# Three transposes of a hybrid block in TensorE's transpose mode, with a buffer of their own for B and C

## The chip, the cores and the metric

The kernel runs on one core of a Trainium2 chip. Inputs and weights come from HBM, and the output goes back to HBM. The metric is the device time of one execution in microseconds; a profiled execution is one such run, recorded by the hardware profiler. Engines are named as in the profile: PE (TensorE matmul), PEld (TensorE weight load), DVE (VectorE), ACT (ScalarE), POOL (GpSimd), SP (the queue of the DMAs).

## The reference

The input is x, 16 images of 64 channels and 32 x 32 positions. Three layers follow one another.

1. Cross attention between the two images of a pair, after a group norm: four heads, 1024 queries and 1024 keys. `softmax(q.T @ k / 8)` is applied to the values of the other image; then an output projection and the residual.
2. A state-space layer (Mamba with chunks) on layer-normed tokens, forward and backward, added to the residual. It projects each token to z, to x, B and C (128, 32 and 32 numbers) and to one dt for each of four heads; x, B and C pass a causal convolution of four taps and a Silu. With the running decay of `dA = dt * A` a head computes `y[l] = sum over s <= l of (C[l].B[s]) * exp(sum of dA from s+1 to l) * dt[s] * x[s]`, plus `D * x`; then a gate with `silu(z)`, an RMS norm and an output projection.
3. A mixture of eight experts, two for each token, added to the residual.

All of it is in float32, and the result must match it closely.

## The kernel before

The three layers are three phases, written as one order of instructions for each engine, with semaphores between them. No planner is at work: an engine does its list in order.

**Attention (`attention_phase`).** Eight pairs of images, eight units of 512 queries by two heads in each. For every unit the row maxima are found first (VectorE `tensor_reduce` of scores into `half_max`, then `row_max`, [128 queries, 2 heads, 64 columns], of which 4 columns hold numbers). TensorE turns `row_max` (`max_transposed`, line 978): for each of two heads a plain matmul with `row_max` as the weights and the identity as the moving operand writes 64 rows of the buffer `wide`. VectorE makes `neg_max` of it (line 647), which goes into the next unit's scores. `wide` is one buffer that many uses take in turn (`take`).

**The state-space layer (`mamba_phase`).** 32 units w: eight pairs, two directions, two images each. A unit has eight steps, chunks of 128 tokens. TensorE's list for each w is, in this order: `project(w+1)` (z in two halves, then the token projections in four groups `tok`, lines 1310 to 1318), `transpose_scaled_c(w)` (line 1327), in some units the means of a layer norm (`ln_mean`, line 1288), `updates(w, 0)` (1392), `seg(w, 1)` (1338, four uses), `own_tokens(w, 0)` (1406, 1410), in even units the output products `finish` (1431; ms and po for two halves), `transpose_bc(w+1)` (1351), `from_state(w, 0)` (1422), `decays` (1361), `updates(w, 1)`, `own_tokens(w, 1)`, `end_sums` (1369), `c_times_b` (1378), `from_state(w, 1)`, the variances `ln_var` in the norm units, and `seg(w+1, 0)`.

Most of these write one of five PSUM banks, which are taken in strict turn: `mamba_uses` lists the uses in TensorE's order, and `take` waits until the use five places earlier has been read. ScalarE reads a z or tok bank in `gates` (lines 1497 to 1505, which ends with the load of another activation table), scaled C in `keep_scaled_c` (1537), B and C in `keep_bc` (1521, 1522); then come `softplus` (1510, 1512) and `high_part` (1517), `ln_square` in norm units (1479, 1480), and the exponentials of seg (1542). VectorE makes dt and dA (1618, 1621), da_low (1627), the states (1678, 1681), and `weights` (1665), which reads a seg bank and so frees it; `scaled_c` (1645) writes `c_tok`. POOL makes `da_mask` (1763), two products for each seg use, and x_dt (1749).

The two transposes: `transpose_scaled_c` turns `c_tok`, [128 tokens, 4 heads x 32], with four matmuls of 128 columns against the identity in each half. `transpose_bc` turns B and C of eight chunks, which lie in `x_bc` behind the 128 columns of x (192 columns for each chunk): 16 matmuls of 32 columns each, which write 32 rows of the bank each, so that B of chunks 0 to 3, B of chunks 4 to 7, C of 0 to 3 and C of 4 to 7 lie under one another.

**The experts (`moe_phase`)** are not touched. Line 1983 turns the gates there, in bfloat16, by a plain matmul against the identity.

Of the kernel before, what the change touches and what calls it, by code (L numbers as in the profile page):

```python
# [16 lines left out]
ACT = mybir.ActivationFunctionType  # L17
AX_X = mybir.AxisListType.X

P = 128  # L20
# [5 lines left out]
QB_U = HALF // P  # L26
GN_GROUP = 4
D_INNER, D_STATE, M_HEADS, HEADDIM, TAPS = 128, 32, 4, 32, 4
# [47 lines left out]
D_CONV = D_INNER + 2 * D_STATE  # L76
# [201 lines left out]
def attention_phase(k):  # L278
# [9 lines left out]
    with ExitStack() as tmp:  # L288
        def sb(name, shape, dt=F32):
            return tmp.enter_context(nc.sbuf_tensor(name, shape, dt))  # L290
# [38 lines left out]
        row_max = sb("row_max", [P, 2, C])  # L329
# [37 lines left out]
        s_full = sem("s_full")  # L367
# [40 lines left out]
        def head_rows(x):  # L408
            return slice(x * C, (x + 1) * C)
# [21 lines left out]
        with nc.Block() as block:  # L431
# [429 lines left out]
            def _(pe):  # L861
# [112 lines left out]
                def max_transposed(p, at, d):  # L974
                    ps = take(p, at, ("mt", d))
                    pe.wait_ge(s_max, p * UNITS + d + 1)
                    for x in range(2):
                        mm = pe.matmul(ps[head_rows(x), 0:P], row_max[:, x, :], k.const("ident"), start=True, stop=True)
                    mm.then_inc(s_full, 1)

                def fold_heads(p, q, at, m, use):
                    ps = take(p, at, use)
# [39 lines left out]
                for x in range(2):  # L1022
                    for g in range(2):
                        mm = pe.matmul(rows_ps[:, x, g * C:(g + 1) * C], w_vt[head_rows(x), g, :], w_o[head_rows(x), g, :],
                                       start=True, stop=True)
                    mm.then_inc(s_vo, 1)
                for m in range(2):
                    for b in range(2):
                        mm = pe.matmul(o_acc[m * C:(m + 1) * C, 0:1], w_o[:, b, :], b_v[:, b:b + 1], start=(b == 0), stop=(b == 1))
# [8 lines left out]
                for kind, half in PROJECT:  # L1038
                    src = h_cond[0] if kind == "q" else h_cond[1]
                    w = (w_q if kind == "q" else w_k)[:, 0, :]  # L1040
                    for x in range(2):
                        mm = pe.matmul(MADE[kind, half][head_rows(x), :], w[:, head_rows(x)], src[:, half_cols(half)],
                                       start=True, stop=True)
# [20 lines left out]
STEPS = BLK  # L1064
# [64 lines left out]
def mamba_phase(k, ctx):  # L1129
# [5 lines left out]
    with ExitStack() as tmp:  # L1135
        def sb(name, shape, dt=F32):
            return tmp.enter_context(nc.sbuf_tensor(name, shape, dt))
# [12 lines left out]
        ln_buf = sb("ln_buf", [P, N])  # L1150

        z_silu = sb("z_silu", [P, 2, N])
        x_bc = sb("x_bc", [P, 2, STEPS, D_CONV])
        b_chan = sb("b_chan", [2 * D_STATE, HALF])
        c_chan = sb("c_chan", [2 * D_STATE, HALF])
        dt_raw = sb("dt_raw", [P, 2, STEPS, M_HEADS])
# [9 lines left out]
        c_tok = sb("c_tok", [P, STEPS, M_HEADS, D_STATE])  # L1166
# [15 lines left out]
        upd = tmp.enter_context(nc.psum_tensor("upd", [P, QB_U, P], F32))  # L1182
# [3 lines left out]
        s_full = sem("m_full")  # L1186
# [35 lines left out]
        def read(use):  # L1222

            return s_read[AT[use] % BANKS], 1
# [12 lines left out]
        def first_chunk(w, h):  # L1237

            return min(chunk(w, h * QB_U), chunk(w, (h + 1) * QB_U - 1))

        def step_cols(c):
            return slice(c * P, (c + 1) * P)
# [4 lines left out]
        def quarter(q):  # L1247
            return slice(q * D_STATE, (q + 1) * D_STATE)
# [13 lines left out]
        with nc.Block() as block:  # L1262
# [11 lines left out]
            def _(pe):  # L1274
# [46 lines left out]
                def transpose_scaled_c(w):  # L1321

                    for h in range(2):
                        pe.wait_ge(s_ctok, w * 2 + h + 1)
                        ps = take(("ce", w, h))
                        for j in range(QB_U):
                            mm = pe.matmul(ps[:, step_cols(j)], c_tok[:, first_chunk(w, h) + j, :, :].rearrange("p h n -> p (h n)"),
                                           k.const("ident"), start=True, stop=True)
                        mm.then_inc(s_full, 1)

                def seg(w, half):
# [10 lines left out]
                def transpose_bc(v):  # L1342

                    buf = unit(v)[2]
                    for h in range(2):
                        wait_read(pe, ("tok", v, (h + 1) * len(TOK_GROUPS) // 2 - 1))
                    ps = take(("bc", v))
                    for j in range(QB_U):
                        for q in range(4):
                            at = D_INNER + q // 2 * D_STATE  # L1350
                            mm = pe.matmul(ps[quarter(q), step_cols(j)], x_bc[:, buf, q % 2 * QB_U + j, at:at + D_STATE],
                                           k.const("ident"), start=True, stop=True)
                    mm.then_inc(s_full, 1)

                def decays(v):
# [27 lines left out]
                def updates(w, half):  # L1383

                    buf = unit(w)[2]
                    if half == 0:
                        pe.wait_ge(s_xw, w + 1)
                    wait(pe, s_state, states_through(w, QB_U) if half else states_through(w, 0))
                    for s in range(half * QB_U, min((half + 1) * QB_U, STEPS - 1)):
                        c = chunk(w, s)  # L1390
                        for h in range(M_HEADS):
                            mm = pe.matmul(upd[quarter(h), s % QB_U, quarter(h)], x_bc[:, buf, c, D_INNER:D_INNER + D_STATE],
                                           x_w[:, buf, c, h, :], start=True, stop=True, skip_group_check=True)
                    mm.then_inc(s_upd, 1)

# [45 lines left out]
                for w in range(ALL_UNITS):  # L1441
                    v = w + 1
# [32 lines left out]
            def _(act):  # L1475
# [15 lines left out]
                def gates(v):  # L1491
                    buf = unit(v)[2]

                    wait(act, s_yg, (v - 1) * 2)
                    for h in range(2):
                        ps = full(act, ("z", v, h))
                        act.activation(z_silu[:, buf, half_cols(h)], ps[:, :], ACT.Silu).then_inc(*read(("z", v, h)))
                    for grp, chunks in enumerate(TOK_GROUPS):
                        ps = full(act, ("tok", v, grp))
                        cs = slice(chunks[0], chunks[-1] + 1)  # L1500
                        cols = ps[:, 0:len(chunks) * D_TOK].rearrange("p (c x) -> p c x", c=len(chunks))
                        act.activation(dt_raw[:, buf, cs, :], cols[:, :, D_CONV:D_TOK], ACT.Copy)
                        act.activation(x_bc[:, buf, cs, :], cols[:, :, 0:D_CONV], ACT.Silu).then_inc(*read(("tok", v, grp)))

                    act.preload_act_table_set(EXP_LN)

# [57 lines left out]
                for w in range(ALL_UNITS):  # L1564
                    v = w + 1
# [26 lines left out]
            def _(dve):  # L1592
# [46 lines left out]
                def scaled_c(v):  # L1639

                    buf = unit(v)[2]
                    for h in range(2):
                        cs = slice(first_chunk(v, h), first_chunk(v, h) + QB_U)
                        whole = [P, QB_U, M_HEADS, D_STATE]
                        dve.tensor_tensor(c_tok[:, cs, :, :],
                                          x_bc[:, buf, cs, D_INNER + D_STATE:D_CONV].unsqueeze(2).broadcast_to(whole),
                                          decay[:, buf, 1, cs, :].unsqueeze(3).broadcast_to(whole), ALU.mult).then_inc(s_ctok, 1)

                def decayed_x(v):
# [67 lines left out]
                for w in range(ALL_UNITS):  # L1717
                    v = w + 1
# [469 lines left out]
```

## Time and profile before

| what | value |
|---|---|
| median of 3 runs | 2457.36 us (2456.85 to 2662.66) |
| profiled execution, its own time | 2456.89 us |
| its span | 2455.1 us |
| PE busy | 2354.7 us, 96% of the span |
| PEld busy | 1382.5 us, 56% |
| DVE busy | 1625.1 us, 66% |
| ACT busy | 1303.6 us, 53% |
| POOL busy | 1764.6 us, 72% |
| mean granted TensorE clock | 0.987 |

Busy time is the time in which at least one instruction of an engine was running. Matmuls overlap one another, so the busy time of a group of them can be far below their number times the mean duration; the mean is the length of one, and the busy time over the number tells how far apart they come. The span is from the first to the last instruction; the time of the execution has 1.8 us around it. Attention takes the first 1430 us or so of the span, the state-space layer the next 870, the experts the rest.

### The profile page before, as it was taken

What the parts mean: (1) busy time and instruction counts of PE and PEld (TensorE: products, weight loads), DVE (VectorE), ACT (ScalarE), POOL (GpSimd) and SP (SyncE); (2) the same over time, 40 slices, a digit from 0 to 9 for tenths busy, and PEclk for the clock granted to TensorE, in tenths of its full rate; (3) what the DMA queues carried; (4) which work ended last, traced back from release to release, by engine and by line L of the source; (5) the groups of instructions that cost most, each with busy time, mean ns of one, the idle gap of its engine ahead of it and who ended that gap; (6) DMA issues with size and microseconds to landing.
All of it is one profiled execution on the core that took longest, in us unless ns stands there. A gap on an engine that the chain in (4) does not pass through costs nothing. (4 is left out here: it accounts for less than half of the span.)

```text
span 2455.1 us, 50560 instructions
## 1 busy us (share of the span) xinstructions
PE 2354.7 (96%) x20804; PEld 1382.5 (56%) x20804; DVE 1625.1 (66%) x2106; ACT 1303.6 (53%) x2046; POOL 1764.6 (72%) x1101
## 2 busy tenths in 40 slices
PE   6999999999999999999999889999999999999798
PEld 3545545545445444454445437778777787777432
DVE  5776666666666666666766835767667676676677
ACT  3545555555555555455555445666666666666321
POOL 3777777777777777777777758778787787877332
PEclk9999999999999999999999989999999999999899
DMA  4000000000000000000000000000000000000011
GB/s 115 1 9 1 1 9 1 1 10 1 1 10 1 10 1 1 9 1 1 9 1 1 1 15 2 10 2 11 10 2 11 2 10 11 2 11 2 10 35 35
DMA packets 7509, 23.21 MB, mean 9 GB/s; under 512 B 1520, under 2 KB 1520, under 8 KB 7280
## 3 DMA queue, kind: packets, MB, share of 16 engines
q1 hardware_dynamic: 6992, 18.66, 3.2%
q8 instruction: 166, 2.72, 0.5%
q10 hardware_dynamic: 288, 1.32, 0.2%
q14 instruction: 63, 0.52, 0.1%
HBM read 11.58 MB, written 4.19 MB: 6 GB/s over the span
## 5 line engine op out<-in xcount | busy, mean ns | idle before, releaser
L479 POOL TENSOR_TENSOR sums<-sums,prob 128x1024 f32<-128x1024 f32 x384 | 922.6, 2403 | 266.9 <-ACT prob L508 235.5
L636 DVE TENSOR_REDUCE half_max<-rows 128x2 f32<-128x1024 f32 x508 | 621.8, 1224 | 354.3 <-PE rows L924 352.7
L508 ACT ACTIVATE prob<-scores 128x1024 f32<-128x1024 f32 x512 | 497.6, 1024 | 410.6 <-PE scores L948 403.6
L963 PE MATMUL o_acc<-prob,v_keys 128*64 128x512 f32 x2048 | 487.4, 597 | 0.0
L1763 POOL TENSOR_TENSOR da_mask<-consts,da_high 128x512 fp32r<-128x512 f32 x256 | 287.8, 1124 | 190.7 <-DVE da_low L1627 132.5
L1763 POOL TENSOR_TENSOR da_mask<-consts,da_low 128x512 fp32r<-128x512 f32 x256 | 308.8, 1206 | 0.0
L963 PEld LDWEIGHTS o_acc<-prob,v_keys 128*64 128x64 f32 x2048 | 142.3, 137 | 256.5 <-issue 230.7
L924 PE MATMUL rows<-k_hi,q_hi 64*128 64x512 f32 x1016 | 232.8, 454 | 25.2 <-DVE half_max L636 25.1
L924 PEld LDWEIGHTS rows<-k_hi,q_hi 64*128 64x128 f32 x1016 | 95.4, 184 | 218.7 <-issue 151.6
L479 POOL TENSOR_TENSOR sums<-prob 128x1024 f32<-128x1024 f32 x64 | 151.5, 2367 | 88.4 <-ACT prob L508 88.3
L1317 PE MATMUL bank<-w_tok,taps 128*128 128x196 f32 x1024 | 205.0, 339 | 0.0
L948 PE MATMUL scores<-q_hi,k_lo 64*128 64x512 f32 x1024 | 203.0, 393 | 0.0
L944 PE MATMUL scores<-neg_max,a_pick 64*128 64x512 f32 x1024 | 202.3, 391 | 0.0
L948 PE MATMUL scores<-q_lo,k_hi 64*128 64x512 f32 x1024 | 201.3, 389 | 0.0
L948 PE MATMUL scores<-q_hi,k_hi 64*128 64x512 f32 x1024 | 201.1, 389 | 0.0
L1665 DVE TENSOR_TENSOR weights<-bank,g 128x512 f32<-128x512 f32 x256 | 159.0, 682 | 56.3 <-ACT bank L1542 55.7
L1317 PEld LDWEIGHTS bank<-w_tok,taps 128*128 128x128 f32 x1024 | 163.4, 192 | 41.1 <-DVE weights L1665 22.7
L1542 ACT ACTIVATE bank<-bank 128x512 f32<-128x512 f32 x256 | 132.4, 580 | 63.7 <-PE bank L1338 62.9
L1338 PE MATMUL bank<-da_mask,strict 128*128 128x512 f32 x512 | 146.4, 422 | 6.9 <-ACT xc L1480 4.4
L895 PE MATMUL wide<-h_cond,attention_weights 128*64 128x512 f32 x496 | 134.7, 622 | 0.1
L549 ACT ACTIVATE o_log<-wide 128x512 f32<-128x512 f32 x64 | 38.4, 600 | 143.3 <-PE wide L971 143.3
L1338 PEld LDWEIGHTS bank<-da_mask,strict 128*128 128x128 f32 x512 | 92.3, 192 | 37.4 <-issue 15.6
(248 smaller groups left out, 3623.0 us busy)
## 6 DMA issues: line engine op xcount, KB each, us to landing
taps<-taps SPq DMA_DIRECT2D x16, 256.0 KB, 2.9
out_dram<-X SPq DMA_DIRECT2D x32, 128.0 KB, 2.4
X<-in_x_dram SPq DMA_DIRECT2D x6, 512.0 KB, 10.1
h_cond<-in_L_conv_q_cond_dram SPq DMA_DIRECT2D x16, 128.0 KB, 2.9
X<-in_x_dram SPq DMA_DIRECT2D x4, 256.0 KB, 4.4
h_cond<-in_L_conv_k_a_cond_dram SPq DMA_DIRECT2D x8, 128.0 KB, 2.8
h_cond<-in_L_conv_k_b_cond_dram SPq DMA_DIRECT2D x8, 128.0 KB, 3.0
mamba_weights<-in_w_mamba_dram SPq DMA_DIRECT2D x1, 977.0 KB, 16.1
```

The source lines that it names most:

```text
L479: pool.tensor_tensor(sums[:, u % 2, :, :], so_far, prob[:, t % RING, :, :], ALU.add).then_inc(s_sum, 1)
L508: act.activation(prob[:, t % RING, :, :], scores[t % 2][:, :, :], ACT.Exp, scale=float(C) ** -0.5).then_inc(s_exp, 1)
L636: dve.tensor_reduce(half_max[:, u % 2, :, i // 2, i % 2], rows_at(p, r)[:, :, :], AX_X, ALU.max).then_inc(s_rows_free, 1)
L895: mm = pe.matmul(ps[head_rows(x), :], w[:, head_rows(x)], src[:, half_cols(half)], start=True, stop=True)
L924: mm = pe.matmul(rows_at(p, r)[:, x, :], q_hi[rows, group % 2, start:start + P], k_hi[rows, group % 2, half_cols(kh)], start=True, stop=True)
L944: pe.matmul(scores[t % 2][:, x, :], pick[rows, :], neg_max[rows, u % 2, :], start=True, stop=False)
L948: mm = pe.matmul(scores[t % 2][:, x, :], left[rows, g, keys], right[rows, g, queries], start=False, stop=right is q_lo)
L963: mm = pe.matmul(o_acc[head_rows(x), :], v_keys[:, 1 - m, b, h * C:(h + 1) * C], prob[:, t % RING, x, :], start=(b == 0), stop=(b == STEPS ...
L1317: pe.matmul(dst, src(TAP_SHIFT[d][ab], c * P, P), w_tok[:, d, ab, :], start=(ab == 0), stop=False)
L1338: mm = pe.matmul(ps[:, :], strict[:, d, :], da_mask[:, n % RING_D, part, :, :].rearrange("p h l -> p (h l)"), start=(part == 0), stop=(par ...
L1665: dve.tensor_tensor(weights[:, n % RING_W, :, :], bank(("seg", w, s))[:, :].rearrange("p (h l) -> p h l", h=M_HEADS), g[:, buf, step_cols( ...
L1763: mask = pool.tensor_tensor(da_mask[:, n % RING_D, part, :, :], mask_incl(d).unsqueeze(1).broadcast_to([P, M_HEADS, P]), da.unsqueeze(2).b ...
```

## The change

`row_max`, scaled C and B with C are turned by `pe.transpose`, a matmul with the transpose flag set: the data is the weights, the identity is the moving operand, at the full width of 128 columns. For `row_max` one call takes the place of two, for scaled C each call is replaced by one, for B and C four calls take the place of 16. For that, B and C move out of `x_bc` into a buffer of their own, `bc_tok`, in which for each j of 0 to 3 the 128 columns are B of chunk j, B of chunk j + 4, C of chunk j and C of chunk j + 4. ScalarE writes the Silu of a token group by two instructions instead of one, and the reads of B (in `updates`) and of C (in `scaled_c`) go to `bc_tok`.

```diff
@@ max_transposed
-                    for x in range(2):
-                        mm = pe.matmul(ps[head_rows(x), 0:P], row_max[:, x, :], k.const("ident"), start=True, stop=True)
-                    mm.then_inc(s_full, 1)
+                    pe.transpose(ps[:, 0:P], row_max[:, :, :].rearrange("p x c -> p (x c)"), k.const("ident")).then_inc(s_full, 1)
@@ buffers of mamba_phase
-        x_bc = sb("x_bc", [P, 2, STEPS, D_CONV])
+        x_bc = sb("x_bc", [P, 2, STEPS, D_INNER])
+        bc_tok = sb("bc_tok", [P, 2, QB_U, 2, 2, D_STATE])
@@ transpose_scaled_c
-                            mm = pe.matmul(ps[:, step_cols(j)], c_tok[:, first_chunk(w, h) + j, :, :].rearrange("p h n -> p (h n)"),
-                                           k.const("ident"), start=True, stop=True)
+                            mm = pe.transpose(ps[:, step_cols(j)], c_tok[:, first_chunk(w, h) + j, :, :].rearrange("p h n -> p (h n)"),
+                                              k.const("ident"))
@@ transpose_bc
                     for j in range(QB_U):
-                        for q in range(4):
-                            at = D_INNER + q // 2 * D_STATE
-                            mm = pe.matmul(ps[quarter(q), step_cols(j)], x_bc[:, buf, q % 2 * QB_U + j, at:at + D_STATE],
-                                           k.const("ident"), start=True, stop=True)
+                        mm = pe.transpose(ps[:, step_cols(j)], bc_tok[:, buf, j, :, :, :].rearrange("p b q n -> p (b q n)"),
+                                          k.const("ident"))
@@ updates
-                            mm = pe.matmul(upd[quarter(h), s % QB_U, quarter(h)], x_bc[:, buf, c, D_INNER:D_INNER + D_STATE],
+                            mm = pe.matmul(upd[quarter(h), s % QB_U, quarter(h)], bc_tok[:, buf, c % QB_U, 0, c // QB_U, :],
@@ gates (ScalarE)
-                        act.activation(x_bc[:, buf, cs, :], cols[:, :, 0:D_CONV], ACT.Silu).then_inc(*read(("tok", v, grp)))
+                        act.activation(x_bc[:, buf, cs, :], cols[:, :, 0:D_INNER], ACT.Silu)
+                        j, q = chunks[0] % QB_U, chunks[0] // QB_U
+                        act.activation(bc_tok[:, buf, j:j + len(chunks), :, q, :],
+                                       cols[:, :, D_INNER:D_CONV].rearrange("p c (b n) -> p c b n", b=2),
+                                       ACT.Silu).then_inc(*read(("tok", v, grp)))
@@ scaled_c (VectorE)
-                                          x_bc[:, buf, cs, D_INNER + D_STATE:D_CONV].unsqueeze(2).broadcast_to(whole),
+                                          bc_tok[:, buf, :, 1, first_chunk(v, h) // QB_U, :].unsqueeze(2).broadcast_to(whole),
```

## Rows read from the trace of the kernel before

**Rows 1.** Busy time by stretch: us of stretch, then busy and count of each engine, granted clock.
```profile
0.00:1427.00 1427.00, 1383.09 (x8652) 688.86 (x8654) 942.38 (x979) 730.40 (x889) 1053.69 (x448) 0.99 0.03 8
1466.70:2300.00 833.30, 812.39 (x11052) 635.00 (x11052) 555.08 (x923) 525.55 (x1096) 636.86 (x544) 0.99 0.03 7
```

**Rows 2.** Groups by line and shape, whole span: out<-in, count | busy us, mean ns.
```profile
L1327 PE MATMUL bank<-consts,c_tok 128*128 128x128 f32 x512 | 63.2, 277 | 0.0
L1327 PEld LDWEIGHTS bank<-consts,c_tok 128*128 128x128 f32 x512 | 59.7, 192 | 2.3 <-issue 0.2
L1351 PE MATMUL bank<-consts,x_bc 128*32 128x128 f32 x1024 | 34.2, 274 | 0.7 <-issue 0.7
L978 PE MATMUL wide<-consts,row_max 128*64 128x128 f32 x256 | 26.8, 288 | 2.1 <-DVE row_max L640 2.1
L1983 PE MATMUL e_route<-ident,gate_parts 128*64 128x128 bf16 x64 | 3.5, 236 | 4.3 <-DVE gate_parts L1935 4.2
```

**Rows 3.** Order of time, unit w = 11: start, us, engine, line, count, idle before.
```profile
1773.45 0.18 ACT L1502 ACTIVATE dt_raw<-bank 128x8 f32<-128x8 f32 x1
1773.51 0.51 ACT L1503 ACTIVATE x_bc<-bank 128x384 f32<-128x384 f32 x1
...
1775.00 1.87 PEld L1327 LDWEIGHTS bank<-consts,c_tok 128*128 128x128 f32 x16
...
1775.28 0.18 ACT L1502 ACTIVATE dt_raw<-bank 128x8 f32<-128x8 f32 x1 [0.36 <-PE bank L1318]
...
1775.86 1.28 ACT L1505 ACT_TABLE_LOAD   x1
...
1777.15 1.09 ACT L1537 ACTIVATE c_e<-bank 128x512 f32<-128x512 f32 x2
...
1779.73 1.04 POOL L1763 TENSOR_TENSOR da_mask<-consts,da_high 128x512 fp32r<-128x512 f32 x1 [4.24 <-DVE da_low L1627]
...
1781.08 0.89 PEld L1351 LDWEIGHTS bank<-consts,x_bc 128*32 128x32 f32 x32
1781.15 2.48 DVE L1665 TENSOR_TENSOR weights<-bank,g 128x512 f32<-128x512 f32 x4
...
1782.17 0.74 PEld L1422 LDWEIGHTS y_ps<-c_e,state 128*128 128x128 f32 x6 [0.20 <-issue]
...
1782.83 0.53 PEld L1361 LDWEIGHTS bank<-d_a,consts 128*128 128x128 f32 x4
...
1787.52 2.09 PE L1338 MATMUL bank<-da_mask,strict 128*128 128x512 f32 x8
1787.71 1.92 POOL L1749 TENSOR_TENSOR x_dt<-x_bc,dt 128x1024 f32<-128x1024 f32 x1
```

**Rows 4.** Order of time, unit w = 10, and a row of the waits (us, times, longest).
```profile
1748.52 1.87 PEld L1327 LDWEIGHTS bank<-consts,c_tok 128*128 128x128 f32 x16
...
1754.68 2.47 DVE L1665 TENSOR_TENSOR weights<-bank,g 128x512 f32<-128x512 f32 x4
...
1755.41 0.14 PEld L1431 LDWEIGHTS bank<-y_gated,w_out 128*64 128x64 f32 x2 [0.37 <-DVE weights L1665]
1755.76 1.03 PE L1431 MATMUL bank<-y_gated,w_out 128*64 128x512 f32 x4
...
PEld bank L1431 <- DVE weights L1665: 8.7, 26, 0.4
```

**Rows 5.** Order of time, unit w = 9, and a row of the waits.
```profile
1726.62 0.59 ACT L1480 ACTIVATE xc<-bank 128x512 f32<-128x512 f32 x1
...
1727.36 0.71 PE L1338 MATMUL bank<-da_mask,strict 128*128 128x512 f32 x2 [0.48 <-ACT xc L1480]
...
PE bank L1338 <- ACT xc L1480: 4.4, 9, 0.5
```

**Rows 6.** Order of time around one turn of the row maxima.
```profile
807.58 0.44 PE L978 MATMUL wide<-consts,row_max 128*64 128x128 f32 x4
807.95 0.18 PEld L924 LDWEIGHTS rows<-k_hi,q_hi 64*128 64x128 f32 x2 [0.17 <-issue]
```

## The prediction

> **What bounds the kernel now.** I read the busy times by stretch first, then TensorE's groups by shape, then the order of time inside units of the middle stage, then the waits. The stretches [rows 1] show TensorE busy for 812 of 833 us in the stage that holds most of the change (32 units of work, called w), at a granted clock of 0.99, so at the upper level (2.4 GHz), with POOL at 637 us next. In the first stage it is busy for 1383 of 1427 us. TensorE sets the pace in both, so what is taken off its queue comes off the time, unless the next wait on that queue was about to end anyway. That is the question here.
>
> **What the change takes off TensorE.** [rows 2] give the three transposes as they stand. Scaled C: 32 x 2 x 4 = 256 calls leave 512 matmul records, two for each float32 call, against 64 records for 64 calls of the bfloat16 transpose in line 1983. They take 63.2 us, 1.98 us for each unit: a record every 123 ns, a load every 117 ns (59.7 us over 512). B and C: 512 calls, 1024 records, 34.2 us, 1.07 us for each unit, four narrow column groups side by side. Row maxima: 128 calls, 256 records, 26.8 us for 64 uses.
>
> No transpose mode is in this trace. That it makes one load and one matmul of each call is my choice: a bfloat16 call already has one pair, with 55 ns of matmul (3.5 us over 64), and a transpose multiplies nothing that would have to be split into parts. Then the load of 128 float32 columns binds, 117 ns each. Bounds: below, the 55 ns of the matmul alone; above, two pairs as now, 2 x 123 = 246 ns; and beyond that 192 + 275 = 467 ns, a load and a matmul one after the other. I take 117 ns, since all three still load 128 columns each.
>
> The Trainium skill (TensorE: Matmul & The Clock Gate, Terms) calls transpose mode four times faster for float32. It also says (same page, Part 4: PE-mode transpose) that a transpose took about 275 ns inside a kernel. Read as a spacing, that would leave nothing of the gain. The trace here has about that as the length of one record of line 1327, while the next one starts 123 ns later; so I read it as a length.
>
> - Scaled C: 8 x 0.117 = 0.94, with its tail 1.0 us. Gain 0.98 us a unit.
> - B and C: now 1.09 us, from 1781.08 to 1782.17 [rows 3]. After: 4 x 0.117 = 0.47, and about 0.16 for the change from narrow to full width, which comes ahead of the transposes now and not behind them (the 0.20 us of idle loads ahead of line 1422 [rows 3] is that change today). 0.63 us, gain 0.46.
> - Row maxima: now 0.37 us, 807.58 to 807.95 [rows 6], of which 0.17 is the idle ahead of the next load. After: one load and one matmul, 0.17, and that idle: 0.34, gain 0.03. Bounds: with the load hidden 0.15 gained; with a second idle of 0.17, since the neighbours ahead are 64 columns wide and it no longer is, 0.14 lost. I take 0.03, 2 us over 64 uses, in the middle.
>
> The Trainium skill (TensorEngine Tiling (Array Packing), Key Properties) says that a change of tiling mode drains TensorE. By that rule the row maxima would take the lower bound, a loss of 9 us in all; the 0.17 us of idle [rows 6] agrees with a drain of that size.
>
> On the queue alone: 32 x (0.98 + 0.46) + 2 = 48 us.
>
> **What the gain meets.** The middle stage has five PSUM banks in strict turn: a use waits until the use five places earlier was read. Let T be the start of the scaled-C transposes, right behind the last token projection. From T a chain runs beside TensorE: ScalarE reads the last projection (it waited 0.36 us for it), loads a table (1.28 us), keeps scaled C (1.09 us) and does softplus; VectorE makes dt and dA; ScalarE its high part; VectorE the low part, four states, and then the weights, which free the banks of the second half's seg uses. None of it waits for more of the transposes in line 1327 than there is time for in the table load; so it stays where it is, and TensorE, arriving up to 0.98 us earlier, meets it. Three kinds of unit:
>
> - Plain, 9 units (w = 0, 29 and w mod 4 = 3 but the last). T = 1775.00. The decay sums take the bank of seg 4, which VectorE reads from 1781.15 for 0.62 us, till 1781.77; they began at 1782.83 [rows 3]. Without a wait they would now begin at 1781.39. They wait till about 1781.85. Gain 0.98, not 1.44.
> - Finishing, 13 units (w even, 2 to 26). T = 1748.52. The second output product already waits 0.37 us for that read (from 1754.68) and loads at 1755.41 [rows 4]. Its matmuls came at 1755.76 and could come at 1754.78; but they come 0.14 (the load) after the release, at 1755.61 with the delay below. Gain 0.15, then 0.46 of B and C: 0.61. The waits show that hidden wait 26 times, two in each of these units.
> - Norm, 9 units (w mod 4 = 1 up to 25, and 28, 30). The last seg takes the bank of the first mean, which ScalarE copies after softplus, from 1726.62 for 0.59 us; TensorE already idles 0.48 us for it, 9 times in all [rows 5]. All of scaled C's gain goes into that wait; 0.46 of B and C is left, less the delay below: 0.40.
>
> **The added work.** ScalarE's Silu of 384 columns becomes one of 256 and one of 128, 128 more instructions. A short one (8 columns) lasts 0.18 us, but the next one starts 0.06 us later (1773.45, 1773.51 [rows 3]). I take 0.06 each; upper bound 0.18. Three of the four in a unit fit into the 0.36 us of waiting for the last projection (3 x 0.06 = 0.18; at 0.18 each they overrun it by 0.18). The fourth delays the chain: by 0.06 us, at the upper bound by 0.36. Behind it on ScalarE stand the table load, scaled C and softplus, and on VectorE dt; the 0.06 is in the gains above. POOL gets its da_low 0.06 us later and has the fourth mask pair done by 1787.77 (eight products from 1779.73, x_dt begins at 1787.71), while TensorE, whose seg moves from 1787.52 to 1786.54, wants it six of eight records in (2.09 us), some 1.5 us, at 1788.04 [rows 3]. That is 0.27 us to spare in plain units, so this cover is thin. Reads with another stride (states, scaled C, x_dt) move the same elements by as many instructions; nothing for them. No DMA is touched.
>
> **Sum.** 9 x 0.98 + 13 x 0.61 + 9 x 0.40 = 20.4; the last unit's scaled C, near the end, 0.98, and the first unit's B and C 0.46: 22 us. With 2 us of the first stage, 24 us. The profiled execution took 2456.9 us (span 2455.1), 0.5 below the median of 2457.4, so the sum may be set against either: **2433 us**, 1.0% less. Its own range is 2417 (the maxima 8 better; B and C at 55 ns, 32 x 4 x 0.062 = 8 better) to 2444 (the maxima at their loss).
>
> **Rivals.** (a) *All 48 us arrive*: 2409 us. For it: TensorE is busy 97% of the stage. Against it: the waits [rows 4, 5], which already stand where the gain would come. It needs the chain from T to be shorter than I read it. 0.14.
> (b) *The mode doesn't shorten a transpose*: two pairs each, 246 ns. 12 x 0.246 + 0.16 = 3.11 us a unit against 3.05, and 64 x 0.05: 2457 to 2462 us. For it: two records for every plain float32 call of the trace. Or one pair each, but as far apart as a record is long now, 277 ns [rows 2]: 2476. 0.14 for both.
> (c) *The added activations cost what they last*, and the chain is late by 0.36 us in each unit: 32 x 0.30 = 10 us back, 2443. 0.09.
> (d) *Slower*: a load and its matmul don't overlap in this mode, 467 ns each. 12 x 0.467 + 0.16 = 5.76 us against 3.05, 2.7 us over 32 units, less 0.5 in 9 of them, and 64 x 0.27: 99 us, **2556 us**. For it: no row shows transposes of this mode overlapping. Against it: the loads of [rows 2] overlap in their plain form. It decides from about 345 ns for a transpose on: 448 of them then cost 49 us more than now. 0.05.
>
> **The numbers.** Forecast 2433 with 0.58. 2% is 49 us, about what a measurement can tell here: faster by more, below 2408, holds about half of (a) and the last of the forecast's lower tail, 0.13; slower, above 2506, is (d) alone, 0.05; between, 0.82. The range reaches to (a) with its tail and to (b) at 246 ns: 2403 to 2462.
>
> **What would show it.** One record for each transpose (256 at line 1327's place, 128 for B and C) about 117 ns apart; scaled C at 1.0 us a unit, B and C at 0.5 to 0.65. Decay sums in plain units that now wait for VectorE's weights; output products before which TensorE really idles in finishing units; the idle ahead of the last seg of norm units grown from 0.48 to about 1.5 us. ScalarE's activations 0.06 us more apart. If TensorE's idle time doesn't grow while its busy time falls by 45 us, (a) is right and my chain is wrong. If the records stay two a call, it is (b); if loads and matmuls alternate, (d).

## The result, and the profile after

The changed kernel takes 2450.01 us (median of 11 runs, 2447.14 to 2451.36), beside 2455.09 us for the kernel before in the same runs: ratio 0.9972 [0.9965, 0.998]. It is faster, by 0.2 to 0.35%, so by some 7 us (5 to 9) where 24 were forecast. The ratio goes by fast runs alone; one run of the kernel before took 2662.66 us. The profiled execution, at 2447.15 us one of the two fastest of the eleven, has a span of 2445.4 us, 9.7 less than before; all times inside units below are those of profiled executions. First the head of the page: busy time, share of the span, instructions.

```profile
span 2445.4 us, 48000 instructions
...
PE 2319.8 (95%) x19460; PEld 1329.2 (54%) x19460; DVE 1621.3 (66%) x2106; ACT 1308.8 (54%) x2174; POOL 1765.1 (72%) x1101
```

TensorE's busy time fell by 35 us (2354.7 to 2319.8), the span by 9.7. So the work is gone from the queue and most of it has come back as idle time. The stretches of the page's first table show where; columns as in [rows 1], the last two stretches are for later.

```profile
0.00:1427.00 1427.00, 1383.73 (x8486) 684.10 (x8488) 941.96 (x980) 732.61 (x892) 1057.27 (x450) 1.00 0.03 8
1466.70:2300.00 833.30, 781.97 (x9923) 592.12 (x9921) 559.23 (x941) 530.81 (x1224) 641.25 (x553) 0.98 0.03 7
1659.50:1664.00 4.50, 4.50 (x12) 2.43 (x13) 4.41 (x7) 1.57 (x2) 4.50 (x6) 0.69 0.28 62
1761.70:1766.00 4.30, 4.30 (x21) 2.97 (x21) 4.30 (x6) 1.83 (x3) 4.30 (x5) 1.00 0.23 50
```

In the middle stage (second row) TensorE was busy for 812 of 833 us and now is for 782. The groups by line and shape answer to [rows 2]; the last row is seg, the group ahead of which the idle time now stands.

```profile
L1326 PE MATMUL bank<-consts,c_tok 128*128 128x128 f32 x256 | 33.3, 273 | 0.0
L1326 PEld LDWEIGHTS bank<-consts,c_tok 128*128 128x128 f32 x256 | 28.3, 141 | 2.4 <-issue 0.2
L1348 PE MATMUL bank<-consts,bc_tok 128*128 128x128 f32 x128 | 20.9, 286 | 0.8 <-issue 0.8
L977 PE MATMUL wide<-consts,row_max 128*128 128x128 f32 x64 | 21.1, 329 | 2.1 <-DVE row_max L640 2.1
L1337 PE MATMUL bank<-da_mask,strict 128*128 128x512 f32 x512 | 150.0, 426 | 28.7 <-ACT xc L1477 13.1 <-DVE g L1636 11.8 <-POOL da_mask L1764 3.9
```

The transposes are what the prediction took them for: one record and one load for each call (256, 128, 64), 130 ns apart for scaled C (33.3 us over 256), 1.04 us for a unit, and 0.65 us for B and C. One record is 273 ns long, so the 275 ns that the Trainium skill gives (TensorE: Matmul & The Clock Gate, Part 4: PE-mode transpose) fits a length here and not a spacing, as the prediction read it.

The new idle time is in TensorE's waits (us, times, longest).

```profile
PE bank L1337 <- ACT xc L1477: 13.1, 9, 1.5
PE bank L1337 <- DVE g L1636: 11.8, 7, 1.7
PE bank L1337 <- POOL da_mask L1764: 3.9, 9, 0.8
PE bank L1428 <- DVE weights L1666: 3.2, 9, 0.4
PE bank L1358 <- DVE weights L1666: 2.2, 8, 0.6
```

The first, fourth and fifth were forecast: the wait for `xc` of norm units (4.4 us before, [rows 5]), the output products of finishing units, the decay sums of plain ones. The second was not. Before, TensorE never waited for `g` in this way; now it does in seven units, 1.7 us each time.

**What `g` is.** Late in VectorE's list for a unit stand `mask_products` and `step_weights` of the next one. `mask_products` multiplies the two banks that `c_times_b` wrote by the causal mask into `g`, and by that frees them. The first of these banks is the one that the next unit's fourth seg use takes. In the seven units w = 2, 6, ... 26, each right behind a norm unit, a function `ln_taps` stands ahead of `mask_products`: four products (lines 1606 and 1607) that write the normed image for later projections. Here is one such place in the kernel before, w = 10, in order of time.

```profile
1761.24 1.92 POOL L1749 TENSOR_TENSOR x_dt<-x_bc,dt 128x1024 f32<-128x1024 f32 x1
1762.31 1.39 DVE L1605 TENSOR_TENSOR taps<-xc,ln_buf 64x512 f32<-64x512 f32 x1
...
1764.79 2.37 PE L1338 MATMUL bank<-da_mask,strict 128*128 128x512 f32 x8
1765.02 0.68 DVE L1606 TENSOR_TENSOR taps<-xc,ln_buf 64x512 f32<-64x512 f32 x1
...
1765.63 1.27 DVE L1635 TENSOR_TENSOR g<-bank,consts 128x512 f32<-128x512 f32 x2
```

And in the changed one:

```profile
1755.12 1.91 POOL L1750 TENSOR_TENSOR x_dt<-x_bc,dt 128x1024 f32<-128x1024 f32 x1
...
1755.55 2.03 DVE L1606 TENSOR_TENSOR taps<-xc,ln_buf 64x512 f32<-64x512 f32 x1
...
1757.76 1.64 PE L1337 MATMUL bank<-da_mask,strict 128*128 128x512 f32 x6
1758.19 0.68 DVE L1606 TENSOR_TENSOR taps<-xc,ln_buf 64x512 f32<-64x512 f32 x1
...
1758.56 1.23 POOL L1764 TENSOR_TENSOR da_mask<-consts,da_high 128x512 fp32r<-128x512 f32 x1 [1.53 <-PE bank L1337]
1758.89 1.43 DVE L1607 TENSOR_TENSOR taps<-xc,ln_buf 64x512 f32<-64x512 f32 x1
1759.74 1.48 POOL L1764 TENSOR_TENSOR da_mask<-consts,da_low 128x512 fp32r<-128x512 f32 x1
1760.25 1.27 DVE L1636 TENSOR_TENSOR g<-bank,consts 128x512 f32<-128x512 f32 x2
...
1761.07 0.71 PE L1337 MATMUL bank<-da_mask,strict 128*128 128x512 f32 x2 [1.68 <-DVE g L1636]
```

Measure from T, the first scaled-C matmul (1748.61 before, 1742.43 after). POOL's x_dt stands where it stood, T + 12.63 and T + 12.69, since it hangs on ScalarE's chain. TensorE reaches seg 0.85 us earlier (T + 16.18, T + 15.33), and VectorE comes to its first product earlier too, so that more of it lies beside x_dt: 2.03 us and not 1.39. The fourth lies beside a mask of POOL that starts earlier because seg does: 1.43 us and not 0.68. With that `g` comes 0.80 us *later* (T + 17.02, T + 17.82), where TensorE wants its bank 0.85 us earlier. The sum over the seven units is in the groups of VectorE, before and after (before are lines 1605 and 1606):

```profile
L1605 DVE TENSOR_TENSOR taps<-xc,ln_buf 64x512 f32<-64x512 f32 x14 | 14.6, 1042 | 0.0
L1606 DVE TENSOR_TENSOR taps<-xc,ln_buf 64x512 f32<-64x512 f32 x14 | 9.6, 684 | 0.2
```

```profile
L1606 DVE TENSOR_TENSOR taps<-xc,ln_buf 64x512 f32<-64x512 f32 x14 | 19.0, 1355 | 0.0
L1607 DVE TENSOR_TENSOR taps<-xc,ln_buf 64x512 f32<-64x512 f32 x14 | 14.8, 1060 | 0.2
```

Four products took 3.46 us (24.2 over 7) and now take 4.83 (33.8 over 7). The Trainium skill (GPSIMD Engine Reference, Specifications) says that GpSimd shares its SBUF interfaces with VectorE and contends with VectorE instructions that have two SBUF inputs. The trace agrees: these products read `xc` and `ln_buf`, both in SBUF, and stretch, and POOL's mask beside the fourth takes 1.48 us against 1.04 [rows 3]; `g`, which reads a PSUM bank, takes 1.27 us for two in both kernels with masks beside it.

The rows also show how they stretch. x_dt ends at 1763.16 before and at 1757.03 after; the product that began beside it ends 0.54 and 0.55 us later, though it began 0.85 and 1.48 us ahead of x_dt's end. The fourth product ends 0.53 us behind the mask that was running when it began (1759.79, 1760.32). In the two traces all 21 lengthened products end 0.54 or 0.55 us behind the POOL instruction that had begun before them. So such a product does not run more slowly beside POOL: it hardly advances until POOL's instruction has ended.

**After the wait.** Behind three of the seven (w = 6, 14 and 22) the granted clock falls. The third stretch above is 4.5 us behind the wait of w = 6, at 0.69 on the mean (0.50 from 1661.2 to 1664.6 us), and the fourth the same place of w = 10, at 1.00. In order of time:

```profile
1659.35 0.70 PE L1337 MATMUL bank<-da_mask,strict 128*128 128x512 f32 x2 [1.69 <-DVE g L1636]
...
1662.11 1.68 PE L1316 MATMUL bank<-w_tok,taps 128*128 128x196 f32 x4
...
1664.96 0.85 PE L1316 MATMUL bank<-w_tok,taps 128*128 128x196 f32 x4
```

Four token products take 1.68 us, and 0.85 us 2.9 us later: TensorE was at its lower level (1.2 GHz) in between. What it had done before was to idle 1.69 us; the other four units idled as long and the clock stayed.

**By unit.** The time from one unit's first z projection to the next, in us, for the units of the middle stage (from the starts in the order of time). "Behind norm" are the seven finishing units w = 2, 6, ... 26; "other finishing" are w = 4, 8, ... 24. A group has one usual value; a unit more than 0.4 off it is named.

| kernel | norm (7) | behind norm (7) | plain (7) | other finishing (6) |
|---|---|---|---|---|
| before | 25.53 | 27.54 | 22.16 | 25.80 |
| after | 25.10 | 28.05 | 21.62 in four; 23.62, 23.26, 23.54 | 24.95 |
| scaled_c_only | 25.53 | 27.53 | 21.26 | 25.50 |
| bc_only | 25.10 | 28.07 | 21.98, one 25.29 | 25.18 |
| hold_pool | 25.12 | 27.60 | 21.34 | 24.95 |
| hold_xdt | 25.12 | 26.25 | 21.70 | 24.94 |
| copy_hold | 24.68 | 25.53, one 27.56 | 22.16 | 24.77 |

Norm units gain 0.43 us, other finishing units 0.85, plain ones 0.54 where the clock holds. Those behind norm lose 0.51, and the three plain units behind a fall lose 1.1 to 1.5.

### The profile page after: what moved, and what is told of

Read it like the earlier page. It is cut to its first block and busy times, and to the rows that moved or that the text cites. A ratio compares the mean times of both kernels' runs of the same rounds, so it can differ in the third digit from the quotient of the medians.

```text
span 2445.4 us, 48000 instructions
## 1 busy us (share of the span) xinstructions
PE 2319.8 (95%) x19460; PEld 1329.2 (54%) x19460; DVE 1621.3 (66%) x2106; ACT 1308.8 (54%) x2174; POOL 1765.1 (72%) x1101
## 5 line engine op out<-in xcount | busy, mean ns | idle before, releaser
L1764 POOL TENSOR_TENSOR da_mask<-consts,da_high 128x512 fp32r<-128x512 f32 x256 | 299.0, 1168 | 184.7 <-DVE da_low L1628 142.5
L1764 POOL TENSOR_TENSOR da_mask<-consts,da_low 128x512 fp32r<-128x512 f32 x256 | 297.2, 1161 | 0.0
L1337 PE MATMUL bank<-da_mask,strict 128*128 128x512 f32 x512 | 150.0, 426 | 28.7 <-ACT xc L1477 13.1
```

What stands on the lines that cost most here:

```text
L1337: mm = pe.matmul(ps[:, :], strict[:, d, :], da_mask[:, n % RING_D, part, :, :].rearrange("p h l -> p (h l)"), start=(part == 0), stop=(par ...
L1764: mask = pool.tensor_tensor(da_mask[:, n % RING_D, part, :, :], mask_incl(d).unsqueeze(1).broadcast_to([P, M_HEADS, P]), da.unsqueeze(2).b ...
```

## Experiments

Each was timed beside the kernel before on the same chip. "Before" in a diff is the kernel before, "after" the changed one.

**Which part gives what.** `maxima_only` and `scaled_c_only` are the kernel before with that one `pe.transpose`; `bc_only` is the changed kernel with the plain matmuls back for the other two; `buffer_only` has B and C in their own buffer and ScalarE's two Silu instructions, but turns them with the 16 narrow plain matmuls:

```diff
# buffer_only, against bc_only (transpose_bc)
                     for j in range(QB_U):
-                        mm = pe.transpose(ps[:, step_cols(j)], bc_tok[:, buf, j, :, :, :].rearrange("p b q n -> p (b q n)"),
-                                          k.const("ident"))
+                        for q in range(4):
+                            mm = pe.matmul(ps[quarter(q), step_cols(j)], bc_tok[:, buf, j, q // 2, q % 2, :],
+                                           k.const("ident"), start=True, stop=True)
```

> The kernel before with the row maxima alone in transpose mode. In the trace of the changed kernel the state-space stage starts 4.2 us earlier, so if the gain of this part is independent of the others, this runs 4 us faster than before (about 2451 against 2455). If a drain at the change of tile form ate it, as the lower bound of the prediction had it, it is 0 to 9 us slower.

> The kernel before with scaled C alone in transpose mode; x_bc and its Silu stay whole. Theory 1 (collision: in the seven finishing units w = 2, 6, ... 26 VectorE's four products for the next taps run into POOL's x_dt and first masks as TensorE comes earlier, and g, behind them in VectorE's list, frees the bank of seg's fourth use too late): seg comes only 0.2 us earlier in those units, so little collision; 0.7 us gained in each of 9 plain units, 0.2 in 6 finishing ones, none in norm units: 6 to 10 us faster, no drop of the clock behind those units. Theory 2 (the added activations of the buffer make ScalarE's chain late and eat the gain): without them the gain is that of TensorE's queue, 0.9 us in plain and finishing units alike, 20 us or more faster.

> The kernel before with the buffer of B and C and their transposes in transpose mode; scaled C and row maxima as before. Theory 1 (collision): 0.4 to 0.6 us gained in 25 units, 0.5 lost in each of the seven units w = 2, 6, ... 26 since seg comes 0.6 us earlier there, and some of them followed by a lower clock: 5 to 11 us faster, with TensorE waiting for g 1 to 1.7 us in those seven. Theory 2 (added activations): the chain behind them is late in all units, and this is no faster than before or slower.

> The kernel before with the buffer of B and C and the split Silu, but all transposes plain matmuls as before (B and C by 16 narrow ones out of the buffer). Theory 1 (collision): the chain from the last token projection is 0.06 to 0.1 us later, which only norm units feel: 0 to 2 us slower. Theory 2 (added activations): 8 us slower or more, 0.3 us for each unit.

Measured, beside 2455.81 us (the kernel before): maxima 2453.68, 0.9993 [0.9983, 1.0002]; scaled C 2446.88, 0.9966 [0.9954, 0.9978]; B and C 2456.06, 1.0001 [0.9992, 1.0011]; the buffer alone 2458.39, 1.0009 [1.0, 1.0018]. So scaled C alone gives all that the whole change gives (8.9 us, inside the expected 6 to 10), and B and C give nothing where 5 to 11 us were expected, though their transposes do fall to 0.65 us. The buffer alone makes norm units 0.06 us longer and plain ones no longer, so it is not what eats the gain. The waits of `scaled_c_only` and then of `bc_only` say why:

```profile
PE bank L1338 <- ACT xc L1480: 12.8, 9, 1.4
...
PE bank L1338 <- DVE g L1635: 2.1, 7, 0.3
```

```profile
PE bank L1339 <- DVE g L1638: 10.4, 7, 1.5
```

In a unit behind norm, scaled C's gain is swallowed by the wait ahead of the output products, as forecast, so nothing behind it moves and `g` is hardly late (0.3 us). The gain of B and C lies behind that wait and so reaches seg, and brings the wait for `g`. By the table `bc_only` wins 0.43 in seven units, 0.62 in six and 0.18 in six plain ones, and loses 0.53 in the seven behind norm and 3.1 in the one plain unit that comes behind a fall of the clock. The time alone would also fit the rival in its expectation, that the added activations make every unit late; the units that gain speak against it. Its profiled execution is the fastest of ten (2452.82 to 2458.48 us, with mean granted clocks from 0.986 down to 0.983), so the others may hold more such falls; no trace shows them.

**Is it `ln_taps` that is in the way? Two kernels that missed.** `mask_products` goes ahead of the second image's two products, in the changed kernel (`order_after`) and in the one before (`order_before`):

```diff
# VectorE's list (that ln_taps takes the images to write is left out here)
-                    if w > 0 and norm_at(w - 1) is not None:
-                        (ln_taps if norm_at(w - 1) < PAIRS else expert_tokens)(norm_at(w - 1))
+                    taps_of = norm_at(w - 1) if w > 0 else None
+                    if taps_of is not None and taps_of < PAIRS:
+                        ln_taps(taps_of, (0,))
+                    elif taps_of is not None:
+                        expert_tokens(taps_of)
                     if ahead:
                         mask_products(v)
+                    if taps_of is not None and taps_of < PAIRS:
+                        ln_taps(taps_of, (1,))
+                    if ahead:
                         step_weights(v, 0)
```

> The changed kernel with one change in VectorE's list: in the seven units w = 2, 6, ... 26 the products of g come between the taps of image 0 and those of image 1, not behind all four. Theory 1 (collision and order on VectorE): g frees the bank of seg's fourth use some 1.4 to 2 us earlier, TensorE's wait for g (11.8 us in seven) goes, the drops of the clock behind it go too: each of the seven units gains 1.3 us, the next ones 0.3 to 1.9: 12 to 17 us faster than the changed kernel, about 2434. Theory 2 (added activations, or the chain from the last token projection alone): no more than 2 us.

> The kernel before with the same change of VectorE's list. Theory 1: there the bank of seg's fourth use came free just in time (no wait for g in its trace), so 0 to 3 us faster. If the order were simply better by itself, it would gain here what it gains in the changed kernel, 10 us or more.

Measured, beside 2456.43 us: 2460.97, 1.0021 [1.001, 1.0031], and 2467.95, 1.0051 [1.0036, 1.0066]. Both missed: each is some 11 us slower than the kernel that it was made from. The wait for `g` is gone from the waits of `order_after`, but two others stand there:

```profile
PE bank L1309 <- DMA taps<-taps: 9.9, 7, 1.4
...
PE bank L1309 <- DVE weights L1666: 8.6, 15, 0.9
```

The copies of `taps` by DMA, which the next z projections read, start where they started in the changed kernel (T + 15.88, T + 15.87); TensorE, no longer held by `g`, now reaches those projections before the copies have landed. So behind the wait for `g` a second one lay hidden, and it hangs on the first two of the four products. The two products that were moved take 1.50 and 1.43 us beside POOL's masks (w = 10) and now stand ahead of the weights, which free the bank of the second z projection. And behind these idle times, 1.41 and 0.88 us in that unit, the granted clock falls in all seven units (0.50 from 1666.3 to 1669.7 us in one of them), so that plain units take 24.6 us. `order_before` shows no such fall; its plain units take 23.7 us. The order takes one wait away and makes two; it says nothing against the wait for `g`, but it doesn't show its worth either.

**Is it POOL beside the products?** The order stays, and POOL is held back until the four products are done: in `hold_pool` ahead of the masks of the second half, in `hold_xdt` ahead of x_dt, and so of those masks too. VectorE raises `s_top` when the two products of an image are done. `hold_xdt_before` is the latter in the kernel before.

```diff
# hold_pool (POOL's list)
                 for w in range(ALL_UNITS):
+                    if w % UNITS_M == UNITS_M - 1 and w // UNITS_M + 1 < PAIRS:
+                        pool.wait_ge(s_top, (w // UNITS_M + 1) * 2)
                     masked_da(w, 1)
```

```diff
# hold_xdt, hold_xdt_before (POOL's list)
                         masked_da(w + 1, 0)
+                        if w % UNITS_M == 2 and w // UNITS_M + 1 < PAIRS:
+                            pool.wait_ge(s_top, (w // UNITS_M + 1) * 2)
                         scaled_x(w + 1)
```

> The changed kernel, with POOL waiting in the seven units until VectorE has written the taps of both images, before it starts the masks of the next unit's second half. Theory 1a (the last taps product is stretched from 0.7 to 1.4 us because POOL's mask runs beside it): that product is back at 0.7 us, g 0.7 us earlier, TensorE's wait for g falls from 1.7 to about 1 us: 5 to 8 us faster, with the drops of the clock fewer. Theory 1b (only the order on VectorE counts, not POOL): no change or slower, as the masks come later.

> The changed kernel, with POOL waiting in the seven units w = 2, 6, ... 26 for all four taps products ahead of x_dt, so that neither x_dt nor a mask runs beside them. Theory (collision of VectorE and POOL): the first taps product, 2.0 us beside x_dt, and the last one, 1.4 us beside a mask, take 0.7 us each; g comes 2 us earlier than in the changed kernel, TensorE's wait for it (1.7 us in each of the seven) goes; those units take 26.4 to 26.9 us and not 28.05, and no lower clock follows: 12 to 16 us faster than the changed kernel, 2434 to 2438. With masks held alone it was 2439.5. If the products take their time from something else, they stay long and the time is 2450 or more.

> The kernel before with the same wait on POOL. Theory: in it g was just in time, so the collision cost next to nothing there: 0 to 3 us faster. If the wait on POOL were simply a better order, it would gain as much here as in the changed kernel, 12 us or more.

Measured: `hold_pool` 2439.52 beside 2456.43, 0.9939 [0.9922, 0.9955]; `hold_xdt` 2432.22 beside 2455.86, 0.99 [0.9886, 0.9915]; `hold_xdt_before` 2452.99, 0.9988 [0.9978, 0.9998]. A wait more, on an engine that isn't the bottleneck, makes the changed kernel 18 us faster (2450.0 to 2432.2), and the one before 3 us. Both holds gave more than was expected (10.5 us against 5 to 8, 17.8 against 12 to 16); 3 us in the kernel before was expected. `hold_xdt` at w = 10, in order of time (T is 1738.94):

```profile
1752.06 0.68 DVE L1606 TENSOR_TENSOR taps<-xc,ln_buf 64x512 f32<-64x512 f32 x1
...
1754.06 0.68 DVE L1607 TENSOR_TENSOR taps<-xc,ln_buf 64x512 f32<-64x512 f32 x1
...
1754.27 2.09 PE L1337 MATMUL bank<-da_mask,strict 128*128 128x512 f32 x8
1754.67 1.27 DVE L1636 TENSOR_TENSOR g<-bank,consts 128x512 f32<-128x512 f32 x2
1754.82 1.92 POOL L1750 TENSOR_TENSOR x_dt<-x_bc,dt 128x1024 f32<-128x1024 f32 x1 [3.14 <-DVE taps L1607]
```

Seg is at T + 15.33, as in the changed kernel; all four products take 0.68 us; `g` is at T + 15.73, not 17.82; and the eight seg records run in one piece. x_dt is 3.2 us later. In the waits of the kernel `g` doesn't occur, the units behind norm are 1.8 us shorter than after (26.25 against 28.05), and the plain units take 21.70, none with a fall of the clock. The hold has a price: POOL's masks come later too, and in the seven plain units TensorE now waits some 0.4 us for one (its waits for `da_mask` are 7.5 us in 17 places, against 3.9 in 9). At w = 11:

```profile
1767.56 0.74 PE L1337 MATMUL bank<-da_mask,strict 128*128 128x512 f32 x2 [0.42 <-POOL da_mask L1764]
```

So plain units take 0.35 us more than in `hold_pool` (21.34). `hold_pool` frees only the fourth product; the first still takes 2.03 us, and a part of the wait is left, without a fall of the clock in a plain unit:

```profile
PE bank L1337 <- DVE g L1636: 6.6, 7, 0.9
```

With the same hold in both, the change is worth 2452.99 - 2432.22 = 20.8 us. Had the hold simply been the better order, it would have gained as much in the kernel before; had the products been long for another reason, they would have stayed long.

**The norm units' wait.** There all of scaled C's gain goes into the wait for ScalarE's `xc`, behind its copy of scaled C and softplus. `copy_dve` moves the copy to VectorE, `copy_dve_before` does so in the kernel before, and `copy_hold` is `copy_dve` with the hold ahead of x_dt.

```diff
# ScalarE's list
                         gates(v)
-                        keep_scaled_c(w)
...
# VectorE's list (keep_scaled_c with dve.tensor_copy)
                         minus_abs(v)
+                        keep_scaled_c(w)
                         steps_da(v)
```

> The changed kernel with the copies of scaled C out of PSUM on VectorE, which waits there for softplus, and not on ScalarE between its table load and softplus. Theory of the chain: softplus, dt, da_low, states and weights come 1.0 us earlier; the waits of norm units (13.1 us for the mean's copy), of plain units (decay sums, last seg) and of finishing units (3.2 us before output products) shrink or go: 0.5 to 1 us in each of 25 units, 12 to 20 us faster. If the chain from the last token projection is not what stops TensorE there, 0 to 3 us.

> The kernel before with the copies of scaled C on VectorE. Theory (the chain from the last token projection stops TensorE only once it arrives earlier): only the 0.48 us wait of 9 norm units is there to be shortened; 3 to 6 us faster, against 14 in the changed kernel. If the chain were as binding without the transposes, 12 us or more.

> The changed kernel with both: scaled C copied by VectorE, and x_dt held on POOL until the taps are made. Theory: the wait for g that is left with the copies on VectorE (10.4 us in seven units) and the drops of the clock behind it (five units at 22.7 us, not 21.0) go: 2435.7 less 10 and 8, about 2418, some 38 us faster than the kernel before. If it stays above 2430, something else holds these units.

Measured: `copy_dve` 2435.71 beside 2456.43, 0.992 [0.9905, 0.9934]; `copy_dve_before` 2449.31 beside 2455.86, 0.9971 [0.996, 0.9983]; `copy_hold` 2424.2 beside 2455.86, 0.9868 [0.9854, 0.9883], the fastest of all, 1.3% below the kernel before, though 2418 was expected. The copy is worth 6 us in the kernel before and 14 in the changed one. In `copy_dve` the wait for `xc` fell from 13.1 to 7.9 us and that for `g` only from 11.8 to 10.4, and five of the seven plain units come behind a fall of the clock (22.67 us; the other two 21.05). The hold took the wait for `g` away again and gave 11.5 us. What is left in `copy_hold` is

```profile
PE bank L1337 <- ACT xc L1477: 8.1, 9, 1.4
PE bank L1337 <- DVE c_e L1674: 8.1, 7, 1.2
```

the second in plain units, as in w = 11:

```profile
1759.07 2.97 DVE L1708 TENSOR_TENSOR X<-X,out_half 128x512 f32<-128x512 f32 x2
...
1763.73 0.71 PE L1337 MATMUL bank<-da_mask,strict 128*128 128x512 f32 x2 [1.16 <-DVE c_e L1674]
```

VectorE comes late to the copy `c_e`, since it still has work of the unit before: two products of SBUF operands, which now lie beside POOL's delayed masks and take 2.97 us, where they took 1.28 in the changed kernel. So the hold moved the overlap, and the plain units lose (22.16 us against 21.70) a part of what the others gain. The one unit of 27.56 us has a fall of the clock in it.

## Why the prediction was wrong

It said 2433 us, 24 less; the change gave 7. The transposes on TensorE's queue, the waits in norm units and the maxima came about as worked out; the step that failed is **"Finishing, 13 units ... Gain 0.15, then 0.46 of B and C: 0.61"**.

- *The transposes.* One pair a call: right. 130 ns apart, not 117, though a load is 111 ns (28.3 us over 256): scaled C 1.04 us, forecast 1.0; B and C 0.65, forecast 0.63. Rivals (b) and (d), two pairs or no overlap, fell with that.
- *The row maxima.* Forecast a gain of 2 us; alone they gave 0.07%, 1.7 us, but with an interval from a gain of 4 to a loss of 0.5, so by the times only the bound of a 9 us loss is excluded. The traces say more: the first z projection starts at 1462.6 to 1464.9 us in the seven traces with transposed maxima and at 1464.4 to 1467.6 in the seven without, 2.3 us earlier on the mean.
- *Norm units.* 0.40 forecast, 0.43 measured, and the wait for `xc` went from 0.5 to 1.5 us as forecast.
- *Finishing units.* The six others gain 0.85, not 0.61. In the seven behind norm the prediction stopped at the output products and B and C, and counted 0.46 as safe behind them. It never followed VectorE's list past the weights to `ln_taps`, `g` and the bank of the fourth seg use. And it let every duration of VectorE and POOL stand, while those of `ln_taps` depended on what ran beside them: they went from 3.45 to 4.83 us. This is 0.61 + 0.51 = 1.12 us a unit, 7.8 us in all.
- *Plain units.* 0.98 forecast. From the scaled-C transposes on most of it came. The order of time of w = 11, where [rows 3] show the kernel before:

```profile
1769.62 0.89 PEld L1326 LDWEIGHTS bank<-consts,c_tok 128*128 128x128 f32 x8
...
1771.84 1.09 ACT L1538 ACTIVATE c_e<-bank 128x512 f32<-128x512 f32 x2
...
1775.10 0.65 PE L1348 MATMUL bank<-consts,bc_tok 128*128 128x128 f32 x4
...
1775.82 2.48 DVE L1666 TENSOR_TENSOR weights<-bank,g 128x512 f32<-128x512 f32 x4
...
1776.66 0.60 PE L1358 MATMUL bank<-d_a,consts 128*128 128x32 f32 x4 [0.24 <-DVE weights L1666]
```

  The decay sums do wait for the weights, and their load begins 7.01 us (0.03 ahead of the matmul) behind the first load of scaled C (6.85 forecast, 7.83 before). From T to the next unit's first projection the gain is 0.83, but T comes 0.30 later after the unit's start, behind the stall of the one before: 0.54. In three of the seven the lower clock turns that into a loss of 1.5, 1.1 and 1.4. Together these seven should have given 6.9 us and lost 1.8, so 8.6 more went missing. About 1 us of it (0.15 in each) was missed in the plain units themselves; the rest comes with the stall: in `hold_pool`, where it is shorter and the clock holds, these units gain 0.82.
- *The added activations.* A group of tokens takes ScalarE 0.48 us instead of 0.43, so 0.05 for the split, forecast 0.06: rival (c) fell.
- *Rival (a)*, all 48 us arrive: no. TensorE idles 30 us more in the middle stage, most of it in the waits shown.

7.8 and 8.6 are 16.4 of the 17 us that were missing, and `hold_xdt`, which makes POOL's x_dt and masks wait for the four products, comes to 2432 us. That this is the forecast's number is partly luck: the hold itself is worth 3 us in the kernel before, so the sum was some 3 us too high even without the stall (20.8 of 24), and with the hold in both the plain units gain 0.35 us (22.05 to 21.70) and not 0.98, the units behind norm 0.72 and not 0.61. That the clock fell in three units and not in the other four with the same wait stays open.

## What to carry to other kernels

When an engine's queue is shortened, follow each thing that now comes earlier to the end of the unit: not only who is waited for next, but what it will run beside, since one of two products that overlap may have to wait for the other. A release that lies behind such an overlap can come later than before although nothing was added to it. A wait on an engine with time to spare, so that its long product starts behind the ones that others wait for, was worth here more than twice what the change itself gave, though it moved some of the overlap to other products.

## What the runs showed of the hardware

- A VectorE product of two SBUF operands (64x512, float32) took 0.68 us alone, 1.43 beside POOL's masks and 2.03 beside POOL's x_dt; POOL's mask went from 1.04 to 1.48 beside it, x_dt not at all (1.92, 1.91). The lengthened products end 0.54 or 0.55 us behind the end of the POOL instruction that had begun before them.
- A load for a transpose of 128 float32 columns is 141 ns long, against 192 for the plain matmul of the same data ([rows 2]).
- The granted clock fell to 0.50 (from 1661.2 to 1664.6 us in w = 6) behind three of seven idle times of 1.7 us, behind none of those that `hold_pool` left, of 0.9, and behind all seven places of `order_after`, which idle twice (1.41 and 0.88 us in w = 10).
